# Sorting two batches together for a mixture of experts: fifteen tiles a pair in place of eleven a batch

## What was changed

The experts of layer 2 are one unit for two batches in place of one unit a batch: 8 units of 11 tiles become 4 units of 15. Pre normalizes and routes both batches, ranks all 1,024 tokens together, with bf16 operands for the ranking, and scatters eight groups of rows. Post gathers both batches and tells them ready separately (`kept`, `x_ready`). Layer 1's finish in the slot of an experts' unit has a second PSUM bank, and no fillers run there. A bias row that was added by one matmul a token tile is added by one matmul for four in several places. The written orders of the slots around layer 2 are new.

```diff
-TILES = NT + NE - 1
+PT = 2 * NT
+TILES = PT + NE - 1
@@ l2_ffn_pre
-    normalize(nc, m, lane, m.x[b], s.h, out_T=s.hT)
-    chosen = gates(nc, m, lane, s.hT, m.weight["l2f_rw"], "l2f_rb", 1, False, a.sel)
+    norms, routes = norm_notes(lane), gate_notes(lane)
+    for i in range(2):
+        normalize(nc, m, lane, m.x[b + i], s.both[i], out_T=s.hT, begun=lane.x_ready(b + i), again=i, held=norms)
+        chosen = gates(nc, m, lane, s.hT, m.weight["l2f_rw"], "l2f_rb", 1, False, sel[:, i * NT:(i + 1) * NT, :],
+                       again=i, held=routes)
...
-        for t in range(NT):
-            nc.tensor.matmul(ranks[:, t, :], m.weight["causalT"], sel[:, t, :], start=(t == 0), stop=True,
-                             skip_group_check=True)
-            for after in range(t + 1, NT):
-                nc.tensor.matmul(ranks[:, after, :], m.weight["ones"], sel[:, t, :], start=False, stop=True,
-                                 skip_group_check=True)
+        for t in range(PT):
+            nc.tensor.matmul(ranks[:, t, :], m.causalb, sel[:, t, :], start=(t == 0), stop=True, skip_group_check=True)
+            ins = nc.tensor.matmul(counts[:, t + 1:PT + 1, :], m.onesb, sel[:, t, :].unsqueeze(1).to_broadcast([P, PT - t, NE]),
+                                   start=False, stop=True, skip_group_check=True)
...
-        for t in range(NT):
+        for t in range(PT):
...
@@ l2_ffn_post
+        for i in range(2):
+            yield 12.0 + i
+            dve.wait_ge(back[i], all_back)
+            nc.vector.scalar_tensor_tensor(out=m.x[b + i], in0=h[:, i * NT:(i + 1) * NT, :], scalar=0.5, in1=m.x[b + i],
+                                           op0=ALU.mult, op1=ALU.add).then_inc(halved, 1)
...
+    lane.kept = {b: kept(0), b + 1: kept(1)}
@@ layer 1's experts
+    banks = (lane.at, bank(m, 5)) if lane.spare else (lane.at,)
+    N = len(banks)
...
-            pe.wait_ge(lane.taken, f + u)
+            pe.wait_ge(lane.taken, f + max(u - N + 1, 0))
@@ one bias matmul for four token tiles
+def add_row_to_all(nc, m, out, name, a=0, b=None):
+
+    i, at, n = m.row_at[name]
+    n = (n if b is None else b) - a
+    row = m.rowparts[:, at + a:at + a + n].unsqueeze(1).to_broadcast([P, NT, n])
+    return nc.tensor.matmul(out.rearrange("p (t n) -> p t n", t=NT), m.three[:, i, :], row, start=False, stop=True,
+                            skip_group_check=True)
@@ units and lanes
-        units = [(sub, b) for sub in range(len(SUBS)) for b in range(B)]
+        units = [(sub, b) for sub in range(len(SUBS)) for b in range(0, B, 2 if names[sub] == "l2_ffn" else 1)]
...
+                lane.x_ready = x_ready(sub)
...
+                lane.spare = k < len(units) and names[units[k][0]] == "l2_ffn" and names[sub] == "l1_ffn"
...
+            if k >= 1 and lane.spare:
+                bank = None
```

More of the change, by code:

```diff
@@ L58 @@
      ("rope_sin", NT * 4), ("neg_half", NT), ("half", NT * 32), ("ones", P),
-     ("fills", NT), ("tiles", TILES)],
+     ("fills", PT), ("tiles", TILES)],
     [("ip_T", NI), ("pv", 4 * DV), ("l0_qkv", 3 * D), ("l0_out", D),
@@ L148, in __init__ @@
         self.pre = self.core = self.post = self.read = nothing
-        self.lane, self.left = None, Left(None, nothing)
+        self.lane, self.left, self.kept = None, Left(None, nothing), {}
 class Lane:
@@ L310, in v_heads, with norm_notes, normalize @@
     return v[:, :, 0:9 * H].rearrange("p t (h e) -> p t h e", e=9)
-def normalize(nc, m, lane, src, dst, ready=None, gain=None, shift=None, out_T=None, col_gain=None, col_shift=None):
+def norm_notes(lane):
+    return lane.note("norm_step"), lane.note("pow_done"), lane.note("norm_ready")
+def normalize(nc, m, lane, src, dst, ready=None, gain=None, shift=None, out_T=None, col_gain=None, col_shift=None,
+              begun=None, again=0, held=None):
     w = lane.w
-    norm_step, pow_done, norm_ready = lane.note("norm_step"), lane.note("pow_done"), lane.note("norm_ready")
+    norm_step, pow_done, norm_ready = held or norm_notes(lane)
     f = lane.fills(1) if out_T is not None else None
@@ L323, in vector @@
         n = Count()
+        if begun is not None:
+            begun(dve)
+        if again > 0:
+            n.up(again * (2 * NT + 1))
+            dve.wait_ge(norm_ready, again * NT)
         if ready is not None:
@@ L338, in vector @@
         yield 3.5
-        dve.wait_ge(pow_done, 1)
+        dve.wait_ge(pow_done, again + 1)
         for t in range(NT):
@@ L365, in tensor @@
         for t in range(NT):
-            pe.wait_ge(norm_ready, NT if gain is not None else t + 1)
+            pe.wait_ge(norm_ready, again * NT + (NT if gain is not None else t + 1))
             ins = nc.tensor.transpose(lane.at[:, t * P:(t + 1) * P], dst[:, t, :], m.weight["ident"])
@@ L418, in tensor @@
                 ins = nc.tensor.matmul(lane.at[:, s:z], src_T[:, t * P:(t + 1) * P], weight[:, s:z],
-                                       start=True, stop=row is None)
-                if row is not None:
-                    ins = add_row(nc, m, lane.at[:, s:z], row, s, z)
+                                       start=s == 0, stop=True, skip_group_check=s > 0)
+            if row is not None:
+                ins = add_row(nc, m, lane.at[:, 0:srcs[-1][3]], row, 0, srcs[-1][3], skip_group_check=True)
             ins.then_inc(lane.filled, 1)
@@ L699, in tensor @@
             ins = nc.tensor.matmul(lane.at[:, t * P:(t + 1) * P], oT[:, t * P:(t + 1) * P], weight,
-                                   start=True, stop=row is None)
-            if row is not None:
-                ins = add_row(nc, m, lane.at[:, t * P:(t + 1) * P], row)
+                                   start=t == 0, stop=True, skip_group_check=t > 0)
+        if row is not None:
+            ins = add_row_to_all(nc, m, lane.at, row)
         ins.then_inc(lane.filled, 1)
@@ L717, in out_project, with gate_notes, gates @@
     return lane.taken, f + 2
-def gates(nc, m, lane, src_T, weight, row, k, keep_probability, sel):
+def gate_notes(lane):
+    return lane.note("exped"), lane.note("gate_step"), lane.note("chosen")
+GATE_STEPS = 9
+def gates(nc, m, lane, src_T, weight, row, k, keep_probability, sel, again=0, held=None):
     w = lane.w
     f = lane.fills(1)
-    shifted, exped, gate_step, chosen = lane.note("shifted"), lane.note("exped"), lane.note("gate_step"), lane.note("chosen")
+    exped, gate_step, chosen = held or gate_notes(lane)
     lg = lane.at[:, 0:NT * NE].rearrange("p (t e) -> p t e", t=NT)
@@ L732, in tensor @@
         for t in range(NT):
-            nc.tensor.matmul(lg[:, t, :], src_T[:, t * P:(t + 1) * P], weight, start=True, stop=False)
-            ins = add_row(nc, m, lg[:, t, :], row)
+            nc.tensor.matmul(lg[:, t, :], src_T[:, t * P:(t + 1) * P], weight, start=t == 0, stop=True,
+                             skip_group_check=t > 0)
+        ins = add_row_to_all(nc, m, lane.at[:, 0:NT * NE], row)
         ins.then_inc(lane.filled, 1)
@@ L743, in vector @@
         n = Count()
+        n.up(again * GATE_STEPS)
         yield 1.5
@@ L782, in gates @@
     lane.add(7.5, tensor=tensor, scalar=scalar, vector=vector)
[L783 removed]
+    return chosen, again + 1
 def spread_row(nc, m, out, vals, chunks):
@@ L1544, in l1_ffn_post, with at @@
     summed = lane.note("summed")
+    banks = (lane.at, bank(m, 5)) if lane.spare else (lane.at,)
+    N = len(banks)
+    def at(u):
+        return banks[(f + u) % N]
     def tensor(pe):
@@ L1549, in tensor @@
             t, e0 = divmod(u, 2)
-            pe.wait_ge(lane.taken, f + u)
-            nc.tensor.matmul(lane.at, s.hT[:, t * P:(t + 1) * P], m.weight["l1f_exp"][:, e0 * HW:(e0 + 1) * HW],
+            pe.wait_ge(lane.taken, f + max(u - N + 1, 0))
+            nc.tensor.matmul(at(u), s.hT[:, t * P:(t + 1) * P], m.weight["l1f_exp"][:, e0 * HW:(e0 + 1) * HW],
                              start=True, stop=False)
-            add_row(nc, m, lane.at, "l1f_exp_b", e0 * HW, (e0 + 1) * HW).then_inc(lane.filled, 1)
+            add_row(nc, m, at(u), "l1f_exp_b", e0 * HW, (e0 + 1) * HW).then_inc(lane.filled, 1)
     def vector(dve):
@@ L1567, in vector @@
                     dve.wait_ge(summed, dve_at.n)
-                ins = nc.vector.scalar_tensor_tensor(out=y[:, t, :], in0=lane.at[:, i * D:(i + 1) * D],
+                ins = nc.vector.scalar_tensor_tensor(out=y[:, t, :], in0=at(u)[:, i * D:(i + 1) * D],
                                                      scalar=s.sel[:, t, e:e + 1], in1=y[:, t, :],
@@ L1787, in l2_ffn_pre @@
     s = m.pre
-    normalize(nc, m, lane, m.x[b], s.h, out_T=s.hT)
-    chosen = gates(nc, m, lane, s.hT, m.weight["l2f_rw"], "l2f_rb", 1, False, a.sel)
     sel = a.sel[:, :, :]
-    f = lane.fills(4)
+    norms, routes = norm_notes(lane), gate_notes(lane)
[3 more added lines that the diff above has]
+                       again=i, held=routes)
+    groups = [range(i, min(i + 4, TILES)) for i in range(0, TILES, 4)]
+    f = lane.fills(1 + len(groups))
```

(165 more changed lines are left out.)

160 lines of the change are left out of this document (45 added, 115 removed), and 8 rows, old and new, of the table SLOT_ORDERS.

## The program it belongs to

```python
def l2_ffn(x):                               # stands twice: around layer 2's attention
    h = layernorm(x)                         # no gain, no shift
    e = argmax(h @ router_w + router_b)      # one expert of 8 for each token
    a, g = split(h @ w1[e] + b1[e])          # 128 -> 2 x 512
    y = (a * sigmoid_gate(g)) @ w2[e] + b2[e]   # 512 -> 128
    return x + 0.5 * y
```

## The kernel as it stood

| | |
|---|---|
| median of 3 runs | 3075.64 us (3075.11 to 3081.56) |
| profiled execution, its own time | 3074.71 us |
| span of that profile | 3072.9 us |
| TensorE matmul busy | 2677.2 us (87%) |
| VectorE busy | 2224.5 us (72%) |
| ScalarE busy | 1702.3 us (55%) |
| GpSimd busy | 794.3 us (26%) |
| chain that ended last, by engine | PE 43%, DVE 25%, ACT 10%, issue 8%, POOL 5%, DMA 3% |
| mean granted TensorE clock | 0.949 |

### Its profile

How to read it: one execution, slowest core, us unless ns; L and a number is a source line. 1 busy time by engine, 2 the same in 40 slices (tenths; PEclk the granted TensorE clock), 3 DMA queues, 4 the chain that set the end, 5 groups by cost and what they waited for, 6 DMA issues and landing times.

```text
span 3072.9 us, 66477 instructions
## 1 busy us (share of the span) xinstructions
PE 2677.2 (87%) x25741; PEld 1740.9 (57%) x25741; DVE 2224.5 (72%) x5320; ACT 1702.3 (55%) x4158; POOL 794.3 (26%) x810
## 2 busy tenths in 40 slices
PE   6878898898888888988778988899988889899998
PEld 3556665544455544568755886565653332466665
DVE  4766568788877677765666447889877777788883
ACT  2344443566622467543476435667765666677773
POOL 1010001111112211112222115646431112555550
PEclk8878998899999999999999999999998899999999
DMA  3623310000000000048500664100100000101001
GB/s 109 229 42 70 68 50 1 1 1 1 1 1 1 1 1 1 14 145 292 188 5 14 216 228 152 25 19 15 29 15 3 1 1 1 25 17 27 17 19 27
DMA packets 134803, 159.51 MB, mean 52 GB/s; under 512 B 82901, under 2 KB 109781, under 8 KB 132954
## 3 DMA queue, kind: packets, MB, share of 16 engines
q1 hardware_dynamic: 131962, 150.08, 16.0%
q0 software_dynamic: 2048, 4.20, 0.4%
q10 hardware_dynamic: 480, 0.98, 0.1%
HBM read 106.53 MB, written 30.61 MB: 45 GB/s over the span
## 4 chain that ended last, share of the span: by engine, by line
PE 43%; DVE 25%; ACT 10%; issue 8%; POOL 5%; DMA 3%; SPq 0%; POOLq 0%; DVEq 0%; ACTq 0%
DVE nm L1221 6%; PE ps L1180 4%; ACT hand L529 3%; PE ps L565 3%; PE ps L2157 3%; PE ps L1157 3%; PE ps L1121 3%; PE ps L1955 2%; PE ps L2323 2%; PE ps L642 2%; POOL ss L2234 2%; PE ps L418 2%; PE ps L263 2%; DVE pre L2243 2%; PE ps L2460 1%
## 5 line engine op out<-in xcount | busy, mean ns | idle before, releaser
L1221 DVE TENSOR_REDUCE nm<-ps 128x2 f32<-128x256 f32 (+2 forms) x704 | 424.2, 636 | 75.7 <-PE ps L1121 50.1
L1270 ACT ACTIVATE core<-ps 128x512 f32<-128x512 f32 x672 | 359.4, 589 | 87.5 <-PE ps L1162 47.1
L359 POOL TENSOR_TENSOR rstd<-ve,weights 128x4 f32<-128x4 f32 x80 | 83.2, 1040 | 934.3 <-DVE ve L336 869.9
L2229 POOL TENSOR_TENSOR pre<-pre,sin 128x512 f32<-128x512 f32 x128 | 234.5, 1852 | 223.3 <-ACT pre L2200 196.0
L1121 PE MATMUL ps<-hand 128*128 128x128 bf16 (+4 forms) x1024 | 246.5, 316 | 46.6 <-DVE nm L1221 41.2
L529 ACT COPY hand<-ps 64x512 bf16<-64x512 bf16 x336 | 194.9, 580 | 129.2 <-PE ps L565 79.3
L1157 PE MATMUL ps<-hand 128*128 128x128 bf16 (+4 forms) x1024 | 225.0, 308 | 18.6 <-ACT hand L529 13.7
L2363 ACT ACTIVATE core<-ps,nm 128x128 f32<-128x128 f32 x512 | 182.5, 381 | 64.0 <-DVE nm L2380 63.0
L2234 POOL TENSOR_TENSOR ss<-ss,weights 128x16 f32<-128x16 f32 x64 | 195.8, 3060 | 71.1 <-DVE ss L2249 69.3
L2157 PE MATMUL ps<-weights,pre 128*128 128x512 f32 x384 | 202.1, 629 | 7.9 <-ACT pre L2203 4.9
L263 PE MATMUL ps<-identb 128*128 128x256 bf16 x1180 | 184.3, 285 | 18.8 <-PEq L3014 14.3
(11 more groups left out here) (351 smaller groups left out, 6649.0 us busy)
## 6 DMA issues: line engine op xcount, KB each, us to landing
hand<-in_experts SPq DMA_DIRECT2D x72, 836.0 KB, 5.8
shear<-post SPq DMA_DIRECT2D x64, 256.0 KB
core<-in_experts SPq DMA_DIRECT2D x16, 836.0 KB, 8.6
core<-shear SPq DMA_DIRECT2D x128, 64.0 KB, 2.2
hand<-hand SPq DMA_DIRECT2D x16, 512.0 KB, 4.4
hand<-hand SPq DMA_DIRECT2D x16, 384.0 KB, 5.6
pre<-sorted_in SPq DMA_DIRECT2D x8, 704.0 KB, 5.0
sorted_out<-core SPq DMA_DIRECT2D x88, 64.0 KB, 2.2
```

Of the source, the lines that this page charges most:

```text
L1221: nc.vector.tensor_reduce(nm_of(unit), src, AX.X, ALU.max, negate=True).then_inc(negmax, 1)
L1270: nc.scalar.activation(prob8[:, i % PROBS, 0:w], m.ps[:, RING[at % NR], 0:w], ACT.Exp).then_inc(ring_out, 1)
L2229: ins = nc.gpsimd.tensor_tensor(o[:, :, :, z:z + hl], x[:, :, :, y0:y0 + hl], sn[:, t, :, z:z + hl].unsqueeze(2).to_broadcast([P, 2, LH, h ...
```

## A guess before measuring

The prediction took the chain through the one sort lane, not the tiles, as the bound. It summed 3076 - 125 + 10 to about 2960 us, with a range of 2915 to 3025.

## Timing with the edit

Faster: a run takes 4.3% less time than it did.

| | before | after |
|---|---|---|
| median | 3075.38 us (4 runs, 3067.73 to 3081.56) | 2941.52 us (4 runs, 2937.12 to 2945.26) |
| ratio, 95% interval | | 0.9565 [0.954, 0.9591] |
| span of the profiled execution | 3072.9 us | 2939.9 us |

What follows compares the result with a forecast made beforehand.

Steps and rivals of the forecast that it cites:

- The bound, "the chain through the one sort lane and not the tiles": Around layer 2's experts after the change: the serial chain through the sort sets the time, not the 60 tiles left.
- the 125 forecast: Both stretches of layer 2's experts: 53 us saved the first time and 72 us the second, together 125 us.
- First stretch, 53 us saved: Layer 2's experts, first time: the second pair's last sorted tiles copied near 1423 instead of 1475.86, about 53 us saved.
- the second bank of layer 1's finish: Layer 1's last post-processing: two banks may save 5 to 10 us, with batch 3's normalization taken at 1376.
- Second stretch, 72 us saved: Layer 2's experts, second time: 15 us projection and 47 us after 1700.65, copy near 1763 instead of 1834.95, 72 us saved.
- The first pair's longer sort, 5 us each: First pair of batches in each of the two stretches: its sort is longer by about 5 us each time.
- Fewer bias matmuls, "about as much" back: Elsewhere in the kernel: fewer bias matmuls give back about as much as the first pair's longer sorts cost.
- The feared other side, waits of the sort in front of the tiles, for 55 us more: In-order queues put post-processing, sort and tile runs in series: 40 us first stretch, 15 us second, 3130 us; slower 0.04.

## Looking back

### Why the prediction was right in the whole and wrong about the bound

The main cause: the change shortened the two stretches of layer 2's experts by 128 us together, through 28 fewer tiles and four fewer handovers at once, and each pays less without the other. With 28 tiles fewer but still eight units the kernel took 3044.6 us for 3070.3, only 26 us less: the runs of tiles lost 98 us, the six gaps between them gave back 44, and the time ahead of, between and behind the two stretches another 28. With four units but TensorE's work of 88 tiles it took 3002.9 us, 67 us less. Both together took 134 us off (2941.5 for 3075.4), some 40 us more than the two parts added.

- **The bound, "the chain through the one sort lane and not the tiles"**: this is the step that failed. It is true of the kernel before in the main, as the eight units with fewer tiles show. It is not true of the kernel after: with TensorE's work of 28 tiles put back there, 61 to 69 of 75 us came back, and with every scatter issued twice, which makes each of the four sorts about 13 us longer, the time rose by 51 us. Sort and tiles both cost their full length now. The sorted rows of the second pair can be read back only when its last scatter has landed and when SyncE has issued the stores of the first pair's tiles that stand ahead of the read-back, and in the kernel after these two end within 0.8 us of each other in both stretches. The longer scatters moved the landing. The tiles put back moved the stores, and most of the way the landing too, since the sort's steps are written between the tiles in the queues. That the total came close in spite of the wrong bound (128 us in the two stretches for the 125 forecast) is in part luck: the sort's end, by which it was reckoned, fell together with that of the tiles, and 9 us more in the first stretch stand against 6 less in the second.
- **First stretch, 53 us saved**: 62 us. The prediction let batch 3's normalization begin at 1376 and the sort take some 47 us (the 39.4 us of a single batch and 7 more). The normalization began at 1366.6 and the first tile of the second pair at 1404.8, 38.2 us later. By the prediction's own measure, the copy of the last sorted tiles, it was 72 us (1404.9 for 1477.1), of which 8 were there before the stretch began. The 39.4 us was read to the first of a batch's three copies of sorted tiles; the same from a pair's normalization to its first copy took 33.1 us, so a pair's sort was shorter than one batch's. From the normalization to the first scatter it took about 15 us where the third batch had taken some 23 before; the scatters did cost twice as much, as forecast, but the landing of the last and the read-back took 7.7 us for 12.1. Whether the second bank of layer 1's finish made the earlier start was not tried alone.
- **Second stretch, 72 us saved**: 66 us, out of two errors that partly cancel. The last sorted tiles were copied at 1702.7, about 70 us behind the start of the attention core's last matmuls at 1632.9, where the prediction had 62. It took 27.6 us from there to the normalization of batch 3 where the prediction gave the projection 15, and there, from 1641.0 to 1658.5, the projection's matmuls stand between the first pair's tiles on TensorE; from the normalization to the last copy it took 42.2 us for the 47 forecast. The first pair's tiles ran from 1641.7 to 1687.8, and the second sort's rows came only after that.
- **The first pair's longer sort, 5 us each**: from the previous core's end to the first tile, 12.8 us for 6.0 in the first stretch and 7.7 for 7.1 in the second. In the first stretch it was not the sort: its first three copies had started by 1312.9 and the fourth at 1314.2, and from 1314.2 to the first tile at 1325.2 TensorE ran the attention's output projection and what follows it, written ahead of the tiles.
- **Fewer bias matmuls, "about as much" back**: 5 us by the medians when done alone, with an interval from 11 us faster to 1 us slower. The prediction's sum is also at odds with its words here: two terms that were to cancel stand in it as +10. Without them it gives 2951 us, and 2941.5 was measured.
- **The feared other side, waits of the sort in front of the tiles, for 55 us more**: the order came in part, since the second pair's rows are read back behind the first pair's tiles and its own tiles run after that, but the price did not. Runs of tiles and gaps together took 248 us for 379 before. At the second handover TensorE waits 5.45 us for the sorted rows, then runs four groups of transposes one by one, with no tile between them, as its timeline in the kernel after shows:

```profile
1689.76 1.13 PE L1975 MATMUL ps<-core 128*128 128x128 f32 x8 [1.08 <-DVE core L2014]
1696.34 1.12 PE L1851 MATMUL ps<-weights,pre 128*128 128x128 f32 x4 [5.45 <-DMA pre<-sorted_in]
1698.14 1.12 PE L1851 MATMUL ps<-weights,pre 128*128 128x128 f32 x4 [0.68 <-ACT hand L1905]
1699.93 1.11 PE L1851 MATMUL ps<-weights,pre 128*128 128x128 f32 x4 [0.68 <-ACT hand L1905]
1701.72 0.90 PE L1851 MATMUL ps<-weights,pre 128*128 128x128 f32 x3 [0.68 <-ACT hand L1905]
1702.41 4.87 PE L1990 MATMUL ps<-hand 128*128 128x128 f32 x32
```

A gap of 15 to 16 us comes twice, where shorter ones of 9.5 to 13.4 us came six times.

What stays open: how much the new written orders, the bf16 ranking and the dropped fillers carry by themselves. The orders belong to the number of units, so they were not taken apart from it here. The kernel with four units and the tiles' matmuls put back has the new ranking, no fillers in these stretches (18.7 us of TensorE's busy time in the second stretch before) and the 28 tiles' work on the other engines left out, so its 67 us are not those of four handovers alone.

### What to carry to other kernels

When a stage has a serial preparation and a run of work, taking work out of the run pays only while the run sets the pace: in this kernel 28 tiles fewer, some 75 us of work, bought 26 us until the handovers were halved too. An engine that is 85 to 91% busy in a stretch can still be paced by another chain, because removed work can come back as gaps; compare the gaps between runs before and after, not the busy shares. After such a change measure again which side bounds, since the answer can turn: here both the sort and the tiles cost their full length afterwards. Look then at every queue that the next preparation passes through, the one that only issues transfers too: with the tiles' matmuls put back, a read-back on SyncE stood behind a store for 6.6 us after its rows had landed.

### What the runs showed of the hardware

The lower of TensorE's two clocks takes part in the price of a gap. In the kernel after, TensorE's clock at the second handover and behind it (windows; length, then busy us of PE, PEld, DVE, ACT and POOL, the granted clock, DMA share and GB/s):

```profile
1690.00:1703.00 13.00, 5.52 (x26) 4.13 (x26) 0.29 (x1) 2.10 (x4) 4.80 (x5) 0.67 0.95 342
1703.00:1720.00 17.00, 14.37 (x101) 12.48 (x100) 10.37 (x36) 8.11 (x24) 6.95 (x6) 0.95 0.47 160
```

TensorE had waited 5.45 us, and the granted clock of the handover is 0.67 on average: it fell from 2.4 to 1.2 GHz at 1694.5, in that wait, and rose again at 1704.8. Four transposes take 1.12 us there; the kernel before took 0.66 us for four at 1791.42, at 2.4 GHz, with tiles of the running unit around them. With eight units and fewer tiles the clock of the same handover was 0.69. So in these traces the longer gaps also slow the first matmuls behind them.

Scatters on GpSimd hold up whatever stands behind them in that queue: with the eight of a sort issued twice during layer 1's attention, the second eight after the first had landed, TensorE waited 13.23 us for a cast that itself takes 0.3 us.

A scatter of 64 KB on GpSimd landed in 2.2 us while the DMA engines were little used (share 0.37), and in 5.3 us while expert weights were read beside it (share 0.97).
